# Attention kernel: value products two steps behind their scores, twelve probability tiles, three stack places

## The diff under test

The value products of a step are issued with the scores of the step two later, not one later (`LAG = 2`). `probs` grows from 8 to 12 tiles. The copy of the accumulator moves from the second to the third step of a group of eight, the reciprocal of the denominators from step 5 to step 6. The stacks of queries and keys hold three units in place of four, and the scratch images of the convolutions lie in places 2 and 0 of the query stack instead of 0 and 1.

```diff
 UNIT_HEADS = 4
 UNITS = IMAGES * HEADS // UNIT_HEADS
 STEPS = NT * NK
-RING = 4
+RING = 3
 ROWS = 64
 MAX_ROW = ROWS - 2
 LEAD = 13
 BANKS = 3
+
+LAG = 2
+PROBS = 4 * (LAG + 1)
 TILES = 4 * STEPS
 GN_EPS, RMS_EPS = 1e-5, 1e-8
 STACK_DMAS, ROW_DMAS, HEAD_DMAS, WEIGHT_DMAS = 12, 8, 8, 6
...
 
         q_stack = sb("q_stack", [128, RING, 2, 4, NT, 128], fp32r)
         k_stack = sb("k_stack", [128, RING, 2, PIXELS], fp32r)
-        probs = sb("probs", [128, 8, HALF])
+        probs = sb("probs", [128, PROBS, HALF])
         values = sb("values", [128, 2, NK, HEADS, 32])
         hid = sb("hid", [128, PIXELS])
         q_full, k_full = sb("q_full", [128, PIXELS]), sb("k_full", [128, PIXELS])
...
         square1, square2, normed2 = k_full[:, :], hid[:, :], q_full[:, :]
         normed1, act1 = k_high[:, :].bitcast(fp32), k_low[:, :].bitcast(fp32)
 
+
         act1_high, act1_low, normed2_high, normed2_low = (
-            q_stack[:, place, i, :, :, :].rearrange("p a b f -> p (a b f)") for place in range(2) for i in range(2))
+            q_stack[:, place, i, :, :, :].rearrange("p a b f -> p (a b f)") for place in (2, 0) for i in range(2))
 
         old_values = values[:, 0, :, :, :].rearrange("p k h i -> p (k h i)")
         inv_rms1, inv_rms2 = old_values[:, 0:PIXELS], old_values[:, PIXELS:2 * PIXELS]
...
                     g = score_head(k)
                     last = nc.tensor.matmul(acc[32 * g:32 * g + 32, lo:hi],
                                             values[:, parity, chunk, UNIT_HEADS * half + g, :],
-                                            probs[:, (4 * s + k) % 8, lo:hi],
+                                            probs[:, (u * TILES + 4 * s + k) % PROBS, lo:hi],
                                             start=(chunk == 0 and lo == 0), stop=(chunk == NK - 1),
                                             skip_group_check=True)
                 if hi == HALF:
...
 
             def weigh_before(u, parity, half, s, lo, hi):
 
-                if s == 0:
+                if s < LAG:
                     if has_unit(u - 1):
                         if half == 0:
-                            weigh_values(u - 1, 1 - parity, 1, STEPS - 1, lo, hi)
+                            weigh_values(u - 1, 1 - parity, 1, s - LAG + STEPS, lo, hi)
                         else:
-                            weigh_values(u - 1, parity, 0, STEPS - 1, lo, hi)
+                            weigh_values(u - 1, parity, 0, s - LAG + STEPS, lo, hi)
                 elif has_unit(u):
-                    weigh_values(u, parity, half, s - 1, lo, hi)
+                    weigh_values(u, parity, half, s - LAG, lo, hi)
 
             def slot(b, parity, half, part=None):
                 u = b * 2 + half
                 for s in steps_of(part):
-                    place = 2 * parity + half
+                    place = u % RING
                     if b == IMAGES - 1 and (half, s) == FIRST_CONV:
                         for k in range(3):
                             scores(u, place, s, k)
...
         def _(act):
             def clear_acc(u, s):
 
-                if s % NK == 1 and has_unit(u if s > 1 else u - 1):
-                    t = 0 if s > 1 else 1
-                    v = u if s > 1 else u - 1
+                if s % NK == LAG and has_unit(u if s > LAG else u - 1):
+                    t = 0 if s > LAG else 1
+                    v = u if s > LAG else u - 1
                     act.wait_ge(pv_done, v * STEPS + NK * (t + 1))
                     at_least(act, heads_in, v * (16 * HEAD_DMAS))
                     nc.scalar.copy(raw[:, :].rearrange("p (c t i) -> p c t i", t=NT, i=128)[:, :, t, :],
...
                             tile = u * TILES + 4 * s + k
                             act.wait_ge(scores_ready, tile + 1)
                             if k == 0:
-                                at_least(act, pv_done, u * STEPS + (s - 1))
-                            nc.scalar.activation(probs[:, tile % 8, :], psum[:, tile % BANKS, :],
+                                at_least(act, pv_done, u * STEPS + (s - LAG))
+                            nc.scalar.activation(probs[:, tile % PROBS, :], psum[:, tile % BANKS, :],
                                                  ACT.Exp, scale=SCALE).then_inc(probs_ready, 1)
                         if k == 1:
                             side_jobs(b, parity, half, s)
...
                     statistics_of_both(0)
 
                     nc.vector.memset(k_stack[:, :, :, :].bitcast(fp32), 1.0).then_inc(stacks_set, 1)
-                if half == 0 and s == 5 and has_image(b - 1):
+                if half == 0 and s == 6 and has_image(b - 1):
                     invert_denominators(b - 1)
 
             def slot(b, parity, half, part=None):
```

## What the kernel has to compute

```python
hid = group_norm(x)                                  # x: 16 x 128 x 1024
q, k, v = split(qkv_w @ hid + qkv_b)                 # 8 heads, 16 channels each
weight = softmax(einsum('bhct,bhcs->bhts', q * scale, k * scale))
a = einsum('bhts,bhcs->bhct', weight, v)
x = x + proj_w @ a + proj_b
x = x + conv_w @ gelu(rmsnorm(x)) + conv_b
x = x + w2 @ gelu(w1 @ rmsnorm(x) + b1) + b2
```

## Where the time went without the edit

| | |
|---|---|
| median of 3 runs | 1671.47 us (1670.27 to 1671.72) |
| profiled execution, its own time | 1672.58 us |
| its span in the profile | 1670.6 us |
| PE (TensorE matmul) busy | 1606.7 us, 96% |
| DVE (VectorE) busy | 1454.5 us, 87% |
| ACT (ScalarE) busy | 1341.3 us, 80% |
| POOL (GpSimd) busy | 335.6 us, 20% |
| mean granted TensorE clock | 0.983 of full speed |

### Profiler output for the unedited kernel

One profiled execution on the slowest core, in us unless ns is written; L12 is line 12 of the kernel. 1 busy time (PEld: TensorE's weight loads), 2 busy tenths in 40 slices (PEclk: granted clock), 3 DMA queues, 4 the chain that ended last, 5 costly groups with the idle time before them and its releaser, 6 DMA issues.

```text
span 1670.6 us, 29685 instructions
## 1 busy us (share of the span) xinstructions
PE 1606.7 (96%) x10602; PEld 673.0 (40%) x10602; DVE 1454.5 (87%) x2415; ACT 1341.3 (80%) x2478; POOL 335.6 (20%) x411
## 2 busy tenths in 40 slices
PE   4999999999999999999999999999999998899999
PEld 2433333333333333333333333333333332455555
DVE  4999999999999999999999999999999994455552
ACT  2288888888888888888888888888888887666664
POOL 3101111111111111111121212121211122322220
PEclk9599999999999999999999999999999998999999
DMA  5233333333333333333333333333333320234332
GB/s 115 32 47 59 59 59 60 59 60 59 58 61 58 60 58 61 58 61 58 61 58 60 58 61 58 49 56 50 56 50 57 50 60 29 84 115 115 88 105 75
DMA packets 58610, 105.91 MB, mean 63 GB/s; under 512 B 32864, under 2 KB 33632, under 8 KB 58464
## 3 DMA queue, kind: packets, MB, share of 16 engines
q1 hardware_dynamic: 56160, 95.64, 33.8%
q10 hardware_dynamic: 2304, 8.39, 1.2%
HBM read 34.48 MB, written 9.05 MB: 26 GB/s over the span
## 4 chain that ended last, share of the span: by engine, by line
PE 89%; ACT 4%; DVE 3%; SPq 1%; issue 1%; DMA 1%; POOL 0%; DVEq 0%; ACTq 0%; POOLq 0%
PE psum L730 31%; PE psum L714 19%; PE psum L699 15%; PE psum L843 7%; PE psum L625 4%; ACT probs L985 4%; PE psum L814 2%; PE psum L816 2%; PE psum L815 2%; PE psum L617 2%; DVE maxes L1093 2%; PE psum L662 2%; PE psum L851 1%; SPq L357 1%; DMA q_stack<-rows 0%
## 5 line engine op out<-in xcount | busy, mean ns | idle before, releaser
L1093 DVE TENSOR_REDUCE maxes<-psum 128x1 f32<-128x512 f32 x2048 | 1270.7, 681 | 54.3 <-PE psum L699 45.9
L985 ACT ACTIVATE probs<-psum 128x512 f32<-128x512 f32 x2048 | 1093.2, 601 | 199.3 <-PE psum L714 180.3
L699 PE MATMUL psum<-k_stack,q_stack 62*128 62x512 f32 x2048 | 697.9, 442 | 1.7 <-DVE maxes L1093 0.9
L714 PE MATMUL psum<-q_stack,k_stack 64*128 64x512 f32 x2048 | 691.8, 439 | 5.3 <-ACT probs L985 4.2
L730 PE MATMUL psum<-probs,values 128*32 128x512 f32 (+1 forms) x5120 | 573.7, 520 | 22.0 <-ACT probs L985 22.0
L714 PEld LDWEIGHTS psum<-q_stack,k_stack 64*128 64x128 f32 x2048 | 326.8, 186 | 322.8 <-ACT probs L985 278.3
L699 PEld LDWEIGHTS psum<-k_stack,q_stack 62*128 62x128 f32 x2048 | 333.3, 188 | 250.9 <-DVE maxes L1093 188.2
L730 PEld LDWEIGHTS psum<-probs,values 128*32 128x32 f32 x5120 | 100.8, 108 | 225.1 <-issue 140.2
L479 POOL CAST parts<-neg_max 128x16 fp32r<-128x16 f32 x64 | 12.6, 197 | 554.9 <-DVE neg_max L1072 554.9
L843 PE MATMUL psum<-probs,first_weights 128*128 128x512 f32 x256 | 116.6, 598 | 0.9 <-DVE raw L1261 0.9
L995 ACT ACTIVATE probs<-psum,params_sb 128x512 f32<-128x512 f32 x128 | 82.3, 686 | 21.3 <-PE psum L816 14.9
(11 more groups left out here) (95 smaller groups left out, 931.1 us busy)
## 6 DMA issues: line engine op xcount, KB each, us to landing
q_stack<-q_high SPq DMA_DIRECT2D x128, 128.0 KB, 4.0
k_stack<-k_high SPq DMA_DIRECT2D x128, 128.0 KB, 5.2
values<-inv_rms_rows SPq DMA_DIRECT2D x32, 512.0 KB, 5.1
x_sb<-in_x SPq DMA_DIRECT2D x16, 512.0 KB, 7.6
q_stack<-q_low SPq DMA_DIRECT2D x64, 128.0 KB, 6.3
k_stack<-k_low SPq DMA_DIRECT2D x64, 128.0 KB, 7.0
q_stack<-rows SPq DMA_DIRECT2D x512, 2.0 KB
attn<-raw SPq DMA_DIRECT2D x128, 64.0 KB, 2.3
```

The source lines that it names most:

```text
L699: nc.tensor.matmul(bank_of(max_place[tile]), q_stack[used, place, p, chunk % 4, chunk // 4, :], k_stack[used, place, p, HALF * key_half:HA ...
L714: nc.tensor.matmul(psum[:, tile % BANKS, :], k_stack[used, place, p, 128 * chunk:128 * chunk + 128], q_stack[used, place, p, :, t, :], sta ...
L985: nc.scalar.activation(probs[:, tile % 8, :], psum[:, tile % BANKS, :], ACT.Exp, scale=SCALE).then_inc(probs_ready, 1)
L1093: nc.vector.tensor_reduce(maxes[:, chunk // 4, j, 4 * p + chunk % 4, key_half:key_half + 1], bank_of(max_place[max_tile(u, s, k)]), axis=A ...
```

## Timing with the edit

New time over old: 0.985, so faster.

The new kernel takes 1646.25 us (median of 4 runs, 1644.2 to 1648.69) against 1671.60 us (1670.27 to 1672.01): a ratio of 0.985, 95% interval 0.9833 to 0.9867, or 25.35 us less. The forecast was 1657 us, 1647 to 1669: the direction was right, the gain larger than the range allowed.

A forecast was written before the change was run, and what follows sets the result against it. TensorE was taken to set the pace, busy 1033.62 of 1050 us. Of 1671.60 us at most 22.0 come off, to 1649.5; 7.5 given back leave 14.5 of gain: 1657 us, between 1647 and 1669.

The forecast's parts named there:

- a third would be given back: In the attention, new delays of the earlier TensorE return 7.5 us of the gain, leaving 14.5 us.
- At most 22.0 us: Value products in every fourth step: removing their wait for the exponentials saves 22.0 us at most, to 1649.5 us.
- a danger: ScalarE 0.6 us late at the accumulator copy in 64 groups: TensorE pays 38 us, about 1688 us; slower had chance 0.10.
- the 0.36 us that were predicted: Slack for the moved accumulator copy between two sets of value products, if ScalarE is free.
- the banks of VectorE: VectorE's busy time leaves only 31.8 us in the steady attention, so TensorE can meet a bank not yet free.
- The DMAs of the maxima: They take 5.28 us to issue, feed the next eight's scores and stay put while TensorE comes sooner.

## Review

### Why the prediction was right in its mechanism and too small in its size

The prediction said that TensorE paces the attention, that the value products (probabilities times values) would no longer wait for the exponentials, that this wait, 22.0 us of idle time on the page of before, is the most that could come off, and that a third would be given back: 14.5 us of gain. Measured were 25.35 us (1671.60 to 1646.25). The intervals below run from start to start of the value products; they are means over groups of four steps, numbered 0 to 3, of which the attention has 128. In step 3 the products come in two halves, 3a and 3b.

- **The main cause is the wait that was removed.** With it put back alone into the new kernel, by one semaphore wait in every fourth step, the time rose by 19.1 us to 1665.34, and the page showed 21.6 us of waiting there again. With the new kernel taken back to a lag of one, and only the three places of the stacks left, nothing was gained that can be measured (1670.54 us, ratio 0.9997, 0.9988 to 1.0006).
- **"At most 22.0 us" was the step that failed.** It took the idle row for the whole price of the wait and put the old place of the copy at nothing. From start to start of the value products around the wait, the mean fell from 2.188 to 1.974 us. The 0.214 us in each of 128 groups make 27 us, where the row shows 22.0. The wait stood 100 times with 0.22 us each, and the interval fell by 0.28 us where it stood; in the two groups of an image's eight with a side job of TensorE in step 3 next to nothing changed. The difference lies under the last product ahead of the wait: its row is 0.40 us long, but without a wait the value products start 0.33 us after it. The Trainium skill ("Perfetto Trace Analysis", section "Tensor Engine Instruction (MATMUL, LD_WEIGHTS)") says that the end of a matmul is estimated in the profile, not observed. The traces agree: 0.20 us of idle time before, 0.27 us less from the first score to the value products after.
- **The second cost was the copy of the accumulator in its old place.** There it shared a step with a side job of ScalarE and delayed an exponential, and by it a score. The interval behind it, from step 1 to step 2, fell from 1.938 to 1.893 us, which is 6 us in 128 groups. In the kernel before, a copy of a quarter of the columns (the kernel then leaves out three quarters of the attention's sums) brought the same 1.893 us and saved 6.0 us. The prediction saw the moved copy only as a danger. The danger was real but did not come about: the copy ended 0.18 us before it was needed (692.29 to 692.47 us), half the 0.36 us that were predicted, and one exponential later it cost 55.5 us.
- **A third was given back, and where the prediction said: at the banks of VectorE.** The other intervals grew by 0.041 (from 0 to 1), 0.034 (from 3a to 3b) and 0.015 us (from 3b to 0), 11.5 us in 128 groups, about a third of the 33 us gained. The prediction had put a third of a smaller gain, 7.5 us. With the wait put back, the first and the last of the three are back at their old length (3.628 and 1.476 us), so these 7 us come from TensorE being sooner. The traces show what it meets. Between 200 and 1250 us, of some 1600 weight loads of maximum products (the products that VectorE reduces to row maxima), 180 start 0.05 to 0.06 us after the end of a reduction in the new kernel, where the kernel before had 70 and the one with the wait put back 58. One of them, in the new kernel; the reduction ends at 595.56 us:

```profile
594.88 0.68 DVE L1097 TENSOR_REDUCE maxes<-psum 128x1 f32<-128x512 f32 x1
595.61 0.18 PEld L703 LDWEIGHTS psum<-k_stack,q_stack 62*128 62x128 f32 x1
595.83 0.40 PE L703 MATMUL psum<-k_stack,q_stack 62*128 62x512 f32 x1
596.27 0.30 PEld L666 LDWEIGHTS psum<-attn,wp 128*128 128x128 f32 x2 [0.48 <-POOL attn L538]
```

  From this product to the next weight load it is 0.44 us, and 0.33 us at the same place with the wait put back (603.53 to 603.86). The page's idle rows do not show it: VectorE's share at the maximum products is 0.9 us before and after. The DMAs of the maxima, which the prediction also named, cost nothing that can be seen: the first score behind the products 3b starts 0.57 us after them in 97 of 101 groups between 200 and 1240 us, and in 98 of 99 before.
- **The 0.034 us is a reciprocal of VectorE that the change moved by one step,** which the prediction did not name. Once in each image it now stands right ahead of the maxima of a step in which a side job takes a bank too, and the next maximum product waits for its bank. Timeline of the new kernel:

```profile
745.91 0.54 DVE L1124 RECIPROCAL inv<-den 128x64 f32<-128x64 f32 x1
745.94 0.16 PEld L734 LDWEIGHTS psum<-probs,values 128*32 128x32 f32 x8
...
746.37 2.42 DVE L1097 TENSOR_REDUCE maxes<-psum 128x1 f32<-128x512 f32 x4
...
747.06 0.18 PEld L703 LDWEIGHTS psum<-k_stack,q_stack 62*128 62x128 f32 x1 [0.25 <-DVE maxes L1097]
...
747.49 0.16 PEld L734 LDWEIGHTS psum<-probs,values 128*32 128x32 f32 x8 [0.25 <-issue]
```

  The two halves of the value products start 1.55 us apart here (745.94 to 747.49), 1.22 us elsewhere (704.67 to 705.89). Another place for the reciprocal was not tried, so this is read from the trace and not shown by a run. It also fits that the kernel with the wait put back, which has the copy and the reciprocal at their new places, won little of the copy's 6 us within 300 to 1200 us (10.456 against 10.469 us for a group).
- **What stays open:** the last 3 to 4 us, beyond the 21.6 us of the groups. In the last four of the 32 units the traces show 5.1 us less, from 172.2 to 167.2 us between the first value products of the 29th unit and the last of all, where the mean of the groups would make 2.7. With the wait put back the same stretch takes 168.5 us, with the three places alone 172.2. So over 2 us more come off there, and they do not hang on the removed wait or the places; why was not tested. The start (first maximum at 38.8 us after 40.7) varied from 38.2 to 40.7 over all kernels and explains nothing by itself: the kernel that started earliest, the one with the three places alone, was as slow as before.

### What to carry to other kernels

Where engines work in a fixed order, a product that needs another engine's newest result is best placed one stage further back: here it took four more tiles of probabilities and bought 19 us of 1671, with what the earlier TensorE then lost at VectorE's banks already taken off. Price a wait from start to start of the instructions around it, not by its idle row alone; and when a row has vanished, ask whether the interval has shrunk too, because a reorder took the same row from 22.0 to 1.4 us and the kernel became 13 us slower. A job that is moved by one step (a copy, a reciprocal) meets new neighbours, which can save several us or cost more than the main effect brings.

### What the runs showed of the hardware

Products with 64 rows go in pairs: in the kernel before, a score and a maximum product start together (both at 706.23 us), four take 0.66 us, and three took 0.67 us once a reorder had left one alone. The Trainium skill has the ground for it ("TensorEngine Tiling (Array Packing)", section "Key Properties"): tiles of the array work independently and in parallel. The traces agree, and they add that an odd number in a run pays for a whole pair.

What waited for another engine started about 0.05 us after that engine's instruction ended: value products behind an exponential (707.35 to 707.40 us, in the kernel before), a score behind an exponential (704.75 to 704.80), a maximum product behind a reduction (595.56 to 595.61, in the new kernel). Such an interval tells a product that was held from one that was not, also where the profile writes no idle time.
